# Experts 1 to 7 on gathered slots: a routed feed-forward by one-hot matmuls, with ranks counted on TensorE

### What is the reference?

```python
# capacity = ceil(T / E * 1.25) = 160, T = 1024 tokens, E = 8 experts
probs = jax.nn.softmax(tokens @ router_w.T, axis=-1)
top1_idx = jnp.argmax(probs, axis=-1)
top1_prob = jnp.max(probs, axis=-1)
order = jnp.lexsort((-top1_prob, top1_idx))
sorted_e = top1_idx[order]
counts = jnp.bincount(top1_idx, length=E)
start = jnp.cumsum(counts) - counts
pos_in_group = jnp.arange(T) - start[sorted_e]
keep = jnp.zeros((T,), bool).at[order].set(pos_in_group < capacity)
final_e = jnp.where(keep, top1_idx, 0)          # dropped tokens go to expert 0
out = jnp.zeros_like(tokens)
for e in range(E):
    h = jax.nn.relu(tokens @ W1[e] + b1[e])
    y = h @ W2[e] + b2[e]
    out = out + jnp.where((final_e == e)[:, None], y, 0.0)
...
x = _layernorm(x + _L0_attn_ref(...))
x = _layernorm(x + _L0_xattn_ref(x, ctx_768, ...))
x = _layernorm(x + _L0_ffn_ref(x, ...))
```

### Which lines change?

The attention's result stays in SBUF, in tensors that outlive `attention_tail` (new class `Experts`), and the meeting, store and clearing of semaphores at its end are gone. In the tail, the first-layer weights, the biases, the router and tokens of tiles 0 to 3 are loaded near its start; in its last head tiles 0 to 3 are added, normalized and turned. Only expert 0, which takes the dropped tokens too, is computed for all 1024 tokens. The row of probabilities is made by transposes on TensorE. VectorE writes for each tile of tokens a matrix in fp16 of ones where the row's token beats the column's, and TensorE multiplies it by the one-hot expert matrix: the counts are the ranks. Each kept token of experts 1 to 7 gets one of 7 * 160 = 1120 slots (`ST` = 9 tiles of slots, the last with 96). A one-hot fp16 matrix `oh` gathers tokens into slots by matmul, tokens split into an fp16 high and low part (`xh`, `xl`); each expert works on its 160 slots in fp32; the results are turned, split into `yh` and `yl`, and a second one-hot matrix `oht` brings them back to the tokens. The first-layer weights are loaded in the tail, the second-layer weights at the start of the experts' stage.

In `attention_tail`, and its end:

```diff
+    T_IN, T_STAT, T_RS, T_NORM, T_TURN = T_Q + UNITS - 1, T_Q + UNITS, T_Q + UNITS + 4, T_Q + UNITS + 8, T_Q + UNITS + 13
...
-                sp.wait_ge(a_nm, 2 * NB)
-                sp.dma_start(xa_out[rows, :].rearrange("(j p) d -> p j d", p=P), xn4[:, :, :]).then_inc(d_xa, 16)
+                sp.dma_start(ex.xb[:, 0:first_block, :], xa_in[0:first_block * P, :].rearrange("(j p) d -> p j d", p=P)).then_inc(d_xa, 16)
+                sp.dma_start(ex.bo_r[:, :], bo.unsqueeze(0).broadcast_to([P, D])).then_inc(d_xa, 16)
+                for dst, wide in ((ex.rwn[:, :], w_ffn["router_w"]), (ex.b1n[:, :], w_ffn["b1"].rearrange("e (c p) -> (e c) p", p=P)),
+                                  (ex.b2n[:, :], w_ffn["b2"]), (ex.b2_0[:, :], w_ffn["b2"][0:1, :].broadcast_to([P, D]))):
+                    sp.dma_start(dst, wide).then_inc(ex.e_w, 16)
+                for e in range(ex.E):
+                    sp.dma_start(ex.w1[:, e, :], w_ffn["W1"][e]).then_inc(ex.e_w, 16)
...
+                    if t == (HEADS - 1) * KT + T_RS:
+                        pool.wait_ge(x_mv, first_block)
+                        nc.gpsimd.tensor_scalar(ex.ve[:, 0:first_block], ex.mv[:, 0:first_block, 1], 1.0, EPS, ALU.mult, ALU.add).then_inc(x_ve, 1)
+                    if t == (HEADS - 1) * KT + T_RS + 1:
+                        pool.wait_ge(x_ve, 1)
+                        nc.gpsimd.tensor_tensor(ex.rs[:, 0:first_block], ex.ve[:, 0:first_block], ex.nh[:, 0:first_block], ALU.pow).then_inc(x_rs, 1)
...
+                    if j == T_TURN and g == HEADS - 1:
+                        turn_bank("tokens")
+                        pe.wait_ge(x_nm, first_block)
+                        for i in range(first_block):
+                            mm = pe.transpose(XP[:, i * P:(i + 1) * P], ex.xb[:, i, :], at.identa[:, :])
+                        mm.then_inc(xp_full, 1)
...
+                    if g == 1 and j == T_FLIP + 2:
+                        dve.wait_ge(d_xa, 32)
+                        v.tensor_tensor(y_all[:, first_block:, :], xn4, ex.bo_r[:, :].unsqueeze(1).broadcast_to([P, NB, D]),
+                                        ALU.add).then_inc(x_bo, 1)
+                    if g == HEADS - 2 and j == T_FLIP + 2:
+                        v.tensor_tensor(ex.xb[:, 0:first_block, :], ex.xb[:, 0:first_block, :],
+                                        ex.bo_r[:, :].unsqueeze(1).broadcast_to([P, first_block, D]), ALU.add).then_inc(x_bo, 1)
...
+                    if g == HEADS - 1 and j == T_IN:
+                        dve.wait_ge(y_sum, UNITS - 1)
+                        dve.wait_ge(x_bo, 2)
+                        v.tensor_tensor(y_all[:, 0:first_block, :], y_all[:, 0:first_block, :], ex.xb[:, 0:first_block, :],
+                                        ALU.add).then_inc(x_in, 1)
+                    if g == HEADS - 1 and j == T_STAT:
+                        dve.wait_ge(x_in, 1)
+                        for i in range(first_block):
+                            v.bn_stats(st_x[:, i, :], y_all[:, i, :]).then_inc(x_st, 1)
+                    if g == HEADS - 1 and j == T_STAT + 1:
+                        for i in range(first_block):
+                            dve.wait_ge(x_st, i + 1)
+                            v.bn_aggr(ex.mv[:, i, :], st_x[:, i, :]).then_inc(x_mv, 1)
+                    if g == HEADS - 1 and T_NORM <= j < T_NORM + first_block:
+                        i = j - T_NORM
+                        dve.wait_ge(x_mv, first_block)
+                        dve.wait_ge(x_rs, 1)
+                        v.tensor_scalar(ex.xb[:, i, :], y_all[:, i, :], ex.mv[:, i, 0:1], ex.rs[:, i:i + 1],
+                                        ALU.subtract, ALU.mult).then_inc(x_nm, 1)
+                    if g == HEADS - 1 and j == T_TURN + 1:
+                        dve.wait_ge(xp_full, use["tokens"] + 1)
+                        v.tensor_copy(ex.xbt[:, 0:first_block * P], XP[:, :]).then_inc(xp_read, 1)
...
-        nc.all_engine_barrier()
-        with nc.Block() as block:
-            @block.sync
-            def _(sp):
-                sp.dma_start(att_out.rearrange("(j p) d -> p j d", p=P), y_all[:, :, :]).then_inc(d_y, 16)
-                sp.wait_ge(d_y, 16)
-        nc.gpsimd.sem_clear(range(nums[0], nums[0] + len(nums)))
-        nc.all_engine_barrier()
```

In `experts_stage`, TensorE (`cap` = 160, `NH` = 4, `IN_BANK` = 3, `GROUPS` are experts 1-3, 4-6 and 7):

```diff
+                def hidden_0(n):
+                    c, h = divmod(n, 2)
+                    if n >= 2:
+                        pe.wait_ge(e_hr, n - 1)
+                    pe.matmul(HP[h][:, :], w1[:, 0, c * P:(c + 1) * P], xbt[:, h * HALF:(h + 1) * HALF],
+                              start=True, stop=True).then_inc(e_h, 1)
...
+                    for p in range(2):
+                        n = 2 * (e - 1) + p
+                        if n >= NHS:
+                            pe.wait_ge(e_hs, n - NHS + 1)
+                        for c in range(2):
+                            mm = pe.matmul(HS[n % NHS][:, c * cap:(c + 1) * cap], w1[:, e, (2 * p + c) * P:(2 * p + c + 1) * P],
+                                           xg[:, cols(e)], start=True, stop=True)
+                        mm.then_inc(e_hp, 1)
...
+                def y_of(e):
+                    pe.wait_ge(e_hs, 2 * e)
+                    if e > 2:
+                        pe.wait_ge(e_ytc, e - 2)
+                    for c in range(FC):
+                        mm = pe.matmul(yt_part(e), w2[:, e, c, :], hs[:, e % 2, c, :], start=(c == 0), stop=(c == FC - 1))
+                    mm.then_inc(e_yt, 1)
...
+                    pe.transpose(TT[b % 2][0:r, 0:P], yt_e[:, b * P:b * P + r], identa[:, :]).then_inc(e_tt, 1)
...
+                    for i in range(TILES):
+                        part = RO[i // NH][:, i % NH * P:(i % NH + 1) * P]
+                        pe.matmul(part, oht[0:r, b, i * P:(i + 1) * P], yh[0:r, b, :],
+                                  start=(b == 0 and i % NH == 0), stop=False, skip_group_check=True)
+                        mm = pe.matmul(part, oht[0:r, b, i * P:(i + 1) * P], yl[0:r, b, :],
+                                       start=False, stop=(b == ST - 1), skip_group_check=True)
...
+                for n in range(FC):
+                    hidden_0(n)
+                pe.wait_ge(e_p, 1)
                 for j in range(TILES):
-                    mm = pe.matmul(YE[0][:, j * E:(j + 1) * E], xbt[:, j * P:(j + 1) * P], rwt[:, :], start=True, stop=True)
-                mm.then_inc(e_lg, 1)
-
-                def hidden(e):
-                    pe.wait_ge(e_w2, 32 * E)
+                    mm = pe.transpose(PR[j // NH][:, j % NH * P:(j % NH + 1) * P], prob[:, j:j + 1].broadcast_to([P, P]),
+                                      identa[:, :])
+                    if j % NH == NH - 1:
+                        mm.then_inc(e_pr, 1)
+                for n in range(FC, 2 * FC):
+                    hidden_0(n)
+                pe.wait_ge(e_hr, 2 * FC)
+                pe.wait_ge(e_w2, 16 * E)
+                for j in range(TILES):
                     for c in range(FC):
-                        for h in range(S // HALF):
-                            n = (e * FC + c) * 2 + h
-                            if n >= 4:
-                                pe.wait_ge(e_hr, n - 3)
-                            pe.matmul(HP[n % 4][:, :], w1[:, e, c * P:(c + 1) * P], xbt[:, h * HALF:(h + 1) * HALF],
-                                      start=True, stop=True).then_inc(e_h, 1)
-
-                hidden(0)
-                pe.wait_ge(e_lgc, 1)
-                for e in range(E):
+                        mm = pe.matmul(Y0[j // NH][:, j % NH * P:(j % NH + 1) * P], hid[:, c, j * P:(j + 1) * P], w2[:, 0, c, :],
+                                       start=(c == 0), stop=(c == FC - 1))
+                    if j % NH == NH - 1:
+                        mm.then_inc(e_y0, 1)
...
+                pe.wait_ge(e_hot, 2)
+                for j in range(TILES):
+                    pe.wait_ge(e_beat, j + 1)
+                    for i in range(TILES):
+                        mm = pe.matmul(CN[:, i * E:(i + 1) * E], beat[:, j, i * P:(i + 1) * P], hot_h[:, j, :],
+                                       start=(j == 0 and i == 0), stop=(j == TILES - 1), skip_group_check=True)
+                mm.then_inc(e_cn, 1)
...
+                for q, (e0, e1) in enumerate(GROUPS):
+                    for j in range(TILES):
+                        pe.wait_ge(e_oh, q * TILES + j + 1)
+                        part, mine = XG[q][:, 0:(e1 - e0) * cap], oh[:, j, (e0 - 1) * cap:(e1 - 1) * cap]
+                        pe.matmul(part, xh[:, j, :], mine, start=(j == 0), stop=False)
+                        mm = pe.matmul(part, xl[:, j, :], mine, start=False, stop=(j == TILES - 1))
+                    mm.then_inc(e_xg, 1)
...
+                for e in range(1, E):
                     if e + 1 < E:
                         hidden(e + 1)
-                    pe.wait_ge(e_hr, (e + 1) * FC * 2)
-                    for j in range(TILES):
```

(227 more changed lines are left out.)

294 lines of the change are left out of this document (173 added, 121 removed).

### Where does the old version spend its time?

One profiled execution on the slowest core, in us unless ns is written; L12 is line 12 of the kernel. 1 busy time (PEld: TensorE's weight loads), 2 busy tenths in 40 slices (PEclk: granted clock), 3 DMA queues, 4 the chain that ended last, 5 costly groups with the idle time before them and its releaser, 6 DMA issues. The chain is left out here.

```text
span 4714.4 us, 105294 instructions
## 1 busy us (share of the span) xinstructions
PE 3969.0 (84%) x38240; PEld 2143.3 (45%) x38240; DVE 3658.0 (78%) x15825; ACT 2850.1 (60%) x9049; POOL 1046.6 (22%) x1207
## 2 busy tenths in 40 slices
PE   4767777648999999999999999999588988898759
PEld 2333343334545445445454454544255555555436
DVE  4787888778888888887888888886678888887541
ACT  2555555535666666666666666667177777777712
POOL 1000000000000000000000000000288878888700
PEclk7555555557999999999999999999599999999969
DMA  2222222100000000000000000000312221222020
GB/s 62 66 70 70 68 70 70 60 3 3 2 4 4 2 4 2 3 4 2 3 2 3 3 2 3 2 2 3 93 39 71 73 73 42 67 72 58 3 57 5
DMA packets 97822, 146.85 MB, mean 31 GB/s; under 512 B 14077, under 2 KB 90549, under 8 KB 92150
## 3 DMA queue, kind: packets, MB, share of 16 engines
q1 hardware_dynamic: 97302, 140.13, 10.7%
HBM read 82.32 MB, written 56.56 MB: 29 GB/s over the span
## 5 line engine op out<-in xcount | busy, mean ns | idle before, releaser
L1270 PEld LDWEIGHTS G<-st,rec_w 128*128 128x128 f16 x19456 | 609.9, 100 | 894.7 <-DVE st L1430 854.6
L1664 POOL TENSOR_TENSOR plt<-pft,pht 128x512 f16<-128x512 f32 x765 | 875.2, 1169 | 244.2 <-DVE pht L1891 163.8
L1270 PE MATMUL G<-st,rec_w 128*128 128x1 f16 x19456 | 684.3, 165 | 286.9 <-DVE st L1430 268.8
L1222 PE MATMUL OA<-pf,vals 128*97 128x512 f32 (+1 forms) x1632 | 855.3, 605 | 0.7
L1166 ACT ACTIVATE st<-hb 32x16 f16<-32x16 f32 x1216 | 259.0, 213 | 704.0 <-DVE hb L1425 703.3
L267 DVE TENSOR_REDUCE mx<-MT 128x1 f32<-128x512 f32 (+1 forms) x832 | 520.9, 661 | 96.0 <-PE MT L1710 92.2
L1659 ACT ACTIVATE pft<-ST,ln_prob 128x512 f32<-128x512 f32 (+1 forms) x816 | 541.0, 687 | 64.1 <-PE ST L1732 63.5
L267 DVE TENSOR_REDUCE mx<-MB 128x1 f32<-128x512 f32 (+1 forms) x832 | 537.4, 660 | 48.2 <-PE MB L259 33.5
L1146 ACT ACTIVATE pf<-SC,ln_prob 128x512 f32<-128x512 f32 (+1 forms) x816 | 560.7, 687 | 20.5
L1657 ACT ACTIVATE pht<-ST,ln_prob 128x512 f16<-128x512 f32 x510 | 350.9, 688 | 264.4 <-PE ST L1732 259.0
L1157 ACT ACTIVATE tf<-G 32x16 f32<-32x16 f32 x1216 | 213.0, 175 | 366.3 <-PE G L1270 338.0
(11 more groups left out here) (321 smaller groups left out, 7484.2 us busy)
## 6 DMA issues: line engine op xcount, KB each, us to landing
vc<-scr_v SPq DMA_DIRECT2D x16, 1644.8 KB, 15.9
kc<-scr_k SPq DMA_DIRECT2D x32, 816.0 KB, 13.1
scr_v<-v_hl SPq DMA_DIRECT2D x24, 1032.0 KB, 5.6
scr_k<-k_hl SPq DMA_DIRECT2D x192, 128.0 KB, 1.7
k<-scr_k SPq DMA_DIRECT2D x16, 816.0 KB, 6.7
w<-in_L_ffn_W SPq DMA_DIRECT2D x16, 256.0 KB, 5.8
xin<-x SPq DMA_DIRECT2D x38, 48.0 KB, 1.8
scr_v<-v_hl SPq DMA_DIRECT2D x2, 774.0 KB, 5.7
```

The lines of the kernel that those rows point to most:

```text
L1222: pe.matmul(OA[0:at.DC + 1, :], at.vals[0:rows, i, :], pf[0:rows, tile % 2, :], start=(i == 0), stop=(i == KT - 1)).then_inc(pv_done, 1)
L1270: mm = pe.matmul(g[:, t, c:c + 1], rec_w[:, c, :], st[:, c:c + 1], start=False, stop=(c == C - 1), skip_group_check=True)
L1664: return eng.tensor_tensor(pl[0:k, t % NP_, :], pf[0:k, t % NP_, :], ph[0:k, t % NP_, :], ALU.subtract)
```

### How long did it take before?

| | before |
|---|---|
| time, median of 3 runs | 4694.61 us (4685.64 to 4712.13) |
| time of the profiled execution | 4716.16 us |
| its span in the trace | 4714.4 us |
| mean granted clock of TensorE | 0.849 of full speed |
| busy: PE, DVE, ACT, POOL | 3969.0, 3658.0, 2850.1, 1046.6 us |
| instructions | 105294 |
| end of the attention's last vector operation | 4476.35 us |

### Did it help?

The kernel now needs 3.3% less time.

| | before | after |
|---|---|---|
| time, median (4 runs each) | 4692.57 us (4685.64 to 4712.13) | 4542.62 us (4533.17 to 4545.85) |
| ratio, 95% interval | | 0.9666 (0.9648 to 0.9683) |
| time of the profiled execution | 4716.16 us | 4545.85 us |
| its span | 4714.4 us | 4544.1 us |
| recurrent stage, to the first load of the tail | 3327.5 us | 3317.6 us |

The change made the kernel 150 us faster. The three lower rows divide the two spans. The change took 162.0 us out of that stage. The tail took 1.7 us more, which is hardly more than it scatters: the tail as changed took 1149 to 1151 us in seven traces, the tail as before 1146 and 1149 us in two.

What follows compares the result with a forecast made beforehand. The last 237 us were taken as one chain, 143 us of it TensorE on eight experts. 10 + 27 + 12 + 36 + 11 = 96 us, 141 less; tail (5) and waits (6) leave 130 less: 4565 us, range 4540 to 4595.

Steps and rivals of the forecast that it cites:

- Start 10 us: From the attention's end to the probabilities: 10 us, 21 less, without store, meeting, loads and work on half the tiles.
- Row, ranks and expert 0 in 27 us: Transposes about 8 us, ranks 14 us, expert 0's 18 us hidden, some counting: about 27 us instead of 54 and one expert.
- Slots 12 us: Between ranks and experts: small operations 2 us, gather matrices on VectorE 10 us, TensorE following closely; 12 us added.
- Experts 1 to 7 in 36 us: On TensorE: 56 fp32 matmuls 19 us, 144 fp16 matmuls back 14 us, turns 3 us; 36 us instead of 143.
- an fp32 matmul of 128 columns takes 0.27 us, so one of 160 takes 0.34: TensorE price in experts 1 to 7: 0.34 us for each 160-column matmul, 19 us for 56.
- fp16 matmuls back cost 0.1 us each: TensorE price for returning results to tokens: 144 fp16 matmuls at 0.1 us each, 14 us.
- End 11 us: End of the experts' stage: last return, sum, norm and store take 11 us.
- Small waits 6 us: Small waits, or TensorE at 1.2 GHz in thin stretches, eat some 6 us more of the gain.
- Tail 5 us longer: The attention's tail gets about 5 us longer by operations put into its queues.
- the 143 us of dense experts: TensorE's 143 us on eight experts, taken as one part of the chain in the last 237 us.
- The strongest counter-case: Attention's tail: early weights and new operations hold up each of 16 heads by 10 us, giving 4725 us; slower had chance 0.02.

### Why was the prediction right in direction and too small in size?

It forecast 4565 us (130 us less than 4694.6), 4540 to 4595. The median is 4542.62 us, 150 us less, at the lower edge; the ratio 0.9666 times 4694.61 us gives 4538 us, just under the range. The two traces show 162.0 us less in the experts' stage and 1.7 us more in the tail, 160.3 us less in all. The medians differ by 10 us less than that; the recurrent stage, which did not change, ended up to 25.2 us apart in ten traces, and that is enough to cover it.

The 160.3 us are 30.3 us more than the 130 us forecast. Of these, 9.3 us come from experts 1 to 7, 8.5 from row, ranks and expert 0, 6 from small waits that did not come on top, 3.3 from the tail, 2.0 from the end, and 1.2 from small differences in the rest.

- Main cause. Most of the gain is that experts 1 to 7 no longer run densely over all 1024 tokens but on 160 gathered slots each: with the dense form put back alone, the experts' stage (from the attention's last vector operation to the end) grew from 76.0 to 169.9 us, by 93.9 us. Ranks by passes over rows that come through DRAM, put back alone, cost 36.6 us (2.2 us of it a later start); the store and reload of the attention's result 9.8 us; the work taken out of the tail again 5.0 us. These four make 145.3 of 162.0 us. The other 16.7 us were not undone by a run, and the chains place them. The start, to the probabilities, went from 31.5 to 10.3 us, of which the runs undid 14.8: that leaves 6.4 us, where loads, the clearing of semaphores and the work on eight tiles lie together and were not taken apart. Nearly all the rest stood behind the ranks: there the kernel before had six tiles of expert 0's second layer in its chain for 16.4 us, 2.72 us each instead of 1.50, as TensorE had been idle through the ranks and was granted 0.50 (1.2 GHz). The dense run does not have them; it has expert 1's first layer there instead, 6.9 us. In the changed kernel the whole second layer of expert 0 runs beside the ranking at 0.93 us a tile (7.41 / 8).
- "Start 10 us", from the attention's end to the probabilities, was right: 10.3 us.
- "Row, ranks and expert 0 in 27 us" missed too: 18.5 us, from probabilities at 4478.4 to counts at 4496.9. The row was in use 5.9 us after the probabilities, not 8. A tile of passes came every 1.25 us, not 1.7: the prediction added up the lengths of operations, but an operation over 128 elements lasts 0.34 us and the next starts 0.26 us after it. Then TensorE, held by expert 0 until 4495.3, was the later of the two, and 64 counting matmuls took 1.6 us.
- "Slots 12 us", from ranks to gathered tokens, was right: 11.5 us.
- "Experts 1 to 7 in 36 us" missed: 26.7 us. This is the step that failed most clearly, at "an fp32 matmul of 128 columns takes 0.27 us, so one of 160 takes 0.34" and "fp16 matmuls back cost 0.1 us each". Both prices divided the length of a short group by its count. In a long run 160 columns take 0.272 us (1.09 / 4), 128 take 0.223 us, and a returning fp16 matmul 0.056 us. In 0.39 us for four fp16 matmuls the last one's own 0.22 us from start to end is contained: (0.39 - 0.22) / 3 is 0.057 us. The 1.10 us for four fp32 matmuls contain a break of about 0.2 us between them and the one-row bias matmul that the dense form puts ahead of each tile's four: without the bias matmul four took 0.89 us. The break lies ahead of the four, since the group of 1.10 us that the prediction read is the last of its kernel, with no matmul behind it. In the kernel before (start, us, what):

```profile
4607.08 0.41 PE YE L2099 x2
4607.50 1.09 PE YE L2101 x8
```

  So 56 matmuls took 15.2 us, not 19, and 144 back 8.1 us, not 14.
- "End 11 us" (sum, norm, store): 9.0 us. "Small waits 6 us": the five measured stretches contain theirs, and sum to 76.0 us, so nothing came on top. "Tail 5 us longer": 1.7 us between the two traces, and at most 5 us between any two (1149 to 1151 us as changed, 1146 and 1149 us as before).
- What it did not see: the 143 us of dense experts were not all arithmetic. With the dense form put back but without its one-row bias matmul the stage was 136.1 us against 169.9 us: leaving out that matmul alone gives 33.8 of the 93.9 us, and giving it 128 rows, with the output unchanged, 21.3 us (148.6 us). The forecast of the gain was not hurt by this, since it took the 143 us whole from the chain, but of the 93.9 us the fewer columns that it reckoned with account for 60.1 us.
- The strongest counter-case, that queued work in the tail would hold up 16 heads by 10 us each, did not come: the whole tail took 1.7 us more.

On the breaks: the Trainium skill, "TensorEngine Tiling (Array Packing)", section Key Properties, says "Changing tiling mode (not just tile) drains the TensorE". If a one-row matmul runs in another mode than one of 128 rows, that rule makes it cost a drain twice a tile. The 0.38 us a tile that went when it was given 128 rows fit this; that it ran in another mode is not shown by any run here, so why the shape costs time stays open. On the prices: the Trainium skill, "TensorE: Matmul & The Clock Gate", section Back-to-back issue gap, says that in a stream of weight load and matmul pairs the spacing is set by both; here matmuls of 96 and of 128 columns, each with a weight load of 128 by 128, had the same 0.223 us, which agrees.

### What carries over to other kernels?

Price a stream of matmuls by the distance between starts in a long run of one shape, not by the length of a short group divided by its count: that length holds the last one's latency and the breaks around the group (0.1 us for an fp16 matmul by the short group, 0.056 us in the stream). If the same matmuls show a higher price in one place than another, look at the shape of what stands between them; a bias matmul of one row cost 0.61 us a tile where four real matmuls cost 0.89. Route first and compute only the slots when ranks and one-hot matrices are cheap: ranking and gathering together took 30 us here, and the seven experts with their return 26.7 us, where seven dense experts took 132 us (18.9 us each).

### What did the runs show of the hardware?

- Four fp32 matmuls of 128 rows and 128 columns, at a granted clock of 1.00, with a one-row fp32 matmul ahead of them: 1.50 us; with one of 128 rows, all but one of them zero: 1.12 us; without it: 0.89 us.
- A 128 by 128 fp32 weight load with its matmul: 0.223 us at 96 and 128 columns, 0.272 us at 160, 0.859 us at 512 (6.87 / 8), all at a granted clock of 1.00.
- VectorE operations over 128 elements in a row: each lasts 0.34 us in the trace, and the next starts 0.26 us after it.
- The same code of the recurrent stage ended between 3302.3 and 3327.5 us in ten executions. That is five times what making things ready in the tail was worth (5.0 us), which only the trace of the stage could show.
